# Unmasked attention: GpSimd makes both parts of the first bank's probabilities

### What is the reference?

```python
def attention(q_in, kv_in):                    # T = 1250, H = 8, HD = 64
    q = (q_in @ Wq.T + bq).reshape(B, T, H, HD) * HD ** (-0.5)
    k = (kv_in @ Wk.T + bk).reshape(B, T, H, HD)
    v = (kv_in @ Wv.T + bv).reshape(B, T, H, HD)
    att = softmax(einsum('bthd,bshd->bhts', q, k))   # the causal one masks first
    return einsum('bhts,bshd->bthd', att, v) @ out_w.T + out_b

spatial = attention(ln_s(x), ln_s(x))          # first, unmasked
temporal = ln_t(x) + causal(ln_t(x))           # second, causal
x = x + attention(spatial, temporal)           # third, unmasked
x = x + gelu(ln_m(x) @ w1.T + b1) @ w2.T + b2
```

### What was edited?

In both unmasked attentions, for every head but the last of the third attention, ScalarE writes the first bank's two chunks as plain float32 into one of two buffers `raw_top` (over the first 1008 columns of the projected queries, so it first waits until the queries of heads 0 and 1 are loaded). Once both passes of a group are there, GpSimd makes the high part from it (a copy) and then the low part (a subtraction), 125 x 504 each, between the pieces of the next head's splits. VectorE no longer makes the low part of that bank, the scores of pass n + 2 wait there for ScalarE's copy alone, and TensorE takes the two chunks last in a group's products, after a wait for GpSimd.

```diff
+        self.los = [[r for r in self.runs[n % self.S] if r[0] or not self.by_pool(n // self.S)]
+                    for n in range(self.N)]
...
+    def by_pool(self, head):
+        return not self.causal and (self.turn, head) != (2, H - 1)
...
-            for c in range(count):
+            order = list(range(count)) if self.causal else list(range(2, count)) + [0, 1]
+            for c in order:
...
+        def raw_top(m):
+            return F[0:P, 504 * (m % 2):504 * (m % 2) + 504]
...
+            def probs_top(K, m):
+                eng.wait_ge(A.hi, K.run(2 * m + 1, 0))
+                hi, lo = (probs(K, m, p, 0, 504) for p in range(2))
+                eng.tensor_copy(hi, raw_top(m)).then_inc(A.top, 1)
+                eng.wait_ge(A.top, K.tops0 + 2 * m + 1)
+                eng.tensor_tensor(lo, raw_top(m), hi.bitcast(F32), ALU.subtract).then_inc(A.top, 1)
+                eng.wait_ge(A.top, K.tops0 + 2 * m + 2)
+
+            def tops(K, head, *which):
+                if head >= 0 and K.by_pool(head):
+                    for g in which:
+                        probs_top(K, head * HG + g)

             def cut_outputs(K):
...
+                    tops(K, H - 1, *((1,), (2, 3))[k])

             def cut_heads(K):
...
+                        now = 2 * hp + b - 1
+                        tops(K, now, 0)          # then the queries' high part and two pieces of keys
...
+                            if part == 1:
+                                tops(K, now, 1)
                         hi_part(KS[b][0:64, :], KS[b][0:64, :].bitcast(F32)).then_inc(A.cut, 1)
+                        tops(K, now, 2)          # then the queries' low part and the values
...
-                    if hp:
-                        if hp == 1:
-                            eng.wait_ge(w_used, UNIT[("qo", "ut", "uc")[K.turn]])
-                        spread(K, hp - 1)
+                        tops(K, now, 3)
+                        if hp and b:
+                            if hp == 1:
+                                eng.wait_ge(w_used, UNIT[("qo", "ut", "uc")[K.turn]])
+                            spread(K, hp - 1)
+                        tops(K, now, 4)
                 u = UNIT[("qo", "ut", "uc")[K.turn]]
                 cut_units(u, u + ahead(K))
+                tops(K, H - 1, 0)
                 cut_outputs(K)
+                tops(K, H - 1, 4)
...  scores (TensorE)
-                            if n >= 2:
-                                eng.wait_ge(A.lo, K.run(n - 2, bank))
+                            if n >= 2 and bank == 0 and K.by_pool((n - 2) // K.S):
+                                eng.wait_ge(A.hi, K.run(n - 2, bank))
+                            elif n >= 2:
+                                eng.wait_ge(A.lo, K.lo(n - 2, bank))
...  values (TensorE)
+                    if c == 0 and K.by_pool(h):
+                        eng.wait_ge(A.top, K.tops0 + 2 * m + 2)
...  probs_hi (ScalarE)
-                        eng.activation(probs_run(K, n, 0, part, lo, hi),
+                        to = probs_run(K, n, 0, part, lo, hi)
+                        if bank == 0 and K.by_pool(n // K.S):
+                            to = (raw_top(m).rearrange("p (c s t) -> p c s t", s=2, t=P + 1)
+                                  [:, :, n % 2, 0:P])
+                        eng.activation(to,
...  attend (ScalarE)
+                if not K.causal:
+                    eng.wait_ge(A.qin0, K.qin0 + 64)
+                    eng.wait_ge(A.qin1, K.qin0 + 64)
...  probs_lo (VectorE)
-                    for bank, part, lo, hi in K.runs[n % K.S]:
+                    for bank, part, lo, hi in K.los[n]:
```

More of the change, by code:

```diff
@@ L120, in __init__ @@
         self.groups0 = (0, H * HG, H * HG + H * 3)[turn]
-        self.runs0 = 0
+        self.los = [[r for r in self.runs[n % self.S] if r[0] or not self.by_pool(n // self.S)]
+                    for n in range(self.N)]
+        self.lo_cum = [sum(len(r) for r in self.los[:n]) for n in range(self.N + 1)]
+        self.runs0 = self.los0 = 0
+        self.tops0 = (0, 0, 2 * H * HG)[turn]
         self.cuts0 = 13 * H * turn
@@ L124, in __init__ @@
         self.pairs0 = H // 2 * turn
+    def by_pool(self, head):
+        return not self.causal and (self.turn, head) != (2, H - 1)
     def after(self, other):
         self.runs0 = other.runs0 + H * other.cum[-1]
+        self.los0 = other.los0 + other.lo_cum[-1]
         return self
@@ L163, in run, with lo @@
         return self.runs0 + n // self.S * self.cum[-1] + self.cum[n % self.S] + upto
+    def lo(self, n, bank):
+        return self.los0 + self.lo_cum[n] + sum(1 for r in self.los[n] if r[0] <= bank)
     def group(self, m):
@@ L187, in chunks @@
         for at, (pair, offset, count) in enumerate(self.pairs_of(m)):
-            for c in range(count):
+            order = list(range(count)) if self.causal else list(range(2, count)) + [0, 1]
+            for c in order:
                 s = 1 if self.causal and c == count - 1 else 0
-                found.append((c, offset + 252 * c + 126 * s, 252 * at + 126 * s, 252 - 126 * s, c == 0, c == count - 1))
+                found.append((c, offset + 252 * c + 126 * s, 252 * at + 126 * s, 252 - 126 * s,
+                              c == order[0], c == order[-1]))
         return found
@@ L409, in gnn_ffn_program @@
               dict(g="ps a v", qk="a", v="ps v", u="a v t", uc="ps v", m1="a v t", m2="ps a v").items()}
-        A = Sems(sem, "att", "qin0 qin1 cut scores negmax exp tr hi lo pv inv ihi ilo bc bot post norm")
+        A = Sems(sem, "att", "qin0 qin1 cut scores negmax exp tr hi lo top pv inv ihi ilo bc bot post norm")
         KS_, KT_, KC_ = Attn(0, False), Attn(1, True), Attn(2, False)
@@ L1136, in values @@
                     last = 2 * m + 1 if not K.causal else h * K.S + min(2 * (m % 3) + 1, K.S - 1)
-                    eng.wait_ge(A.lo, K.run(last, 2))
+                    eng.wait_ge(A.lo, K.lo(last, 2))
                     if m >= 2:
```

### Where does the old version spend its time?

One profiled execution on the slowest core, in us unless ns is written; L12 is line 12 of the kernel. 1 busy time (PEld: TensorE's weight loads), 2 busy tenths in 40 slices (PEclk: granted clock), 3 DMA queues, 4 the chain that ended last, 5 costly groups with the idle time before them and its releaser, 6 DMA issues.

```text
span 1679.9 us, 26358 instructions
## 1 busy us (share of the span) xinstructions
PE 1587.7 (95%) x9714; PEld 1347.7 (80%) x9714; DVE 1127.5 (67%) x1815; ACT 877.5 (52%) x1737; POOL 739.2 (44%) x613
## 2 busy tenths in 40 slices
PE   3888999799999999999999999999999998899998
PEld 2567877688788888888789997878888887678877
DVE  7998727731888888840388885168888887844333
ACT  5894313420788778731277772158878774301100
POOL 3020225044446437143668774353546476632431
PEclk9999999899999999999999999999999999899999
DMA  4000022333111112051223313302111210110112
GB/s 102 20 27 2 26 78 66 118 143 68 31 32 32 31 32 63 2 222 37 62 62 63 75 69 106 80 1 56 37 32 32 59 66 19 39 38 26 50 32 66
DMA packets 37544, 92.40 MB, mean 55 GB/s; under 512 B 6895, under 2 KB 9413, under 8 KB 36784
## 3 DMA queue, kind: packets, MB, share of 16 engines
q1 hardware_dynamic: 37421, 90.78, 20.2%
HBM read 46.19 MB, written 13.86 MB: 36 GB/s over the span
## 4 chain that ended last, share of the span: by engine, by line
PE 80%; DVE 9%; ACT 5%; issue 3%; DMA 1%; POOL 1%; DVEq 0%; SPq 0%; ACTq 0%; POOLq 0%
PE ps L1147 14%; PE ps L1128 13%; PE ps L809 11%; PE ps L810 11%; PE ps L811 11%; PE ps L1113 8%; PE ps L1114 7%; PE ps L1163 1%; ACT F L1324 1%; ACT F L1427 1%; PE ps L1073 1%; ACT F L1436 1%; PE ps L1074 1%; PE ps L1008 1%; PE ps L1014 1%
## 5 line engine op out<-in xcount | busy, mean ns | idle before, releaser
L1337 ACT ACTIVATE R<-ps 125x500 fp32r<-125x500 f32 (+3 forms) x632 | 291.8, 508 | 146.6 <-PE ps L1128 145.1
L1998 DVE TENSOR_REDUCE TB<-ps 125x1 f32<-125x1250 f32 (+4 forms) x240 | 299.5, 1262 | 82.0 <-PE ps L1114 56.4
L634 POOL TENSOR_TENSOR w_hi<-w_raw,zero 128x512 fp32r<-128x512 f32 x95 | 104.4, 1099 | 522.9 <-PE ps L811 288.8
L2007 DVE TENSOR_TENSOR R<-ps,R 125x500 fp32r<-125x500 f32 (+3 forms) x632 | 323.9, 568 | 11.7 <-ACT R L1337 11.7
L1324 ACT ACTIVATE F<-ps,TB 125x1250 f32<-125x1250 f32 (+4 forms) x240 | 275.9, 1156 | 90.0 <-DVE TB L1998 90.0
L1147 PE MATMUL ps<-R 125*128 125x252 f32 (+1 forms) x2080 | 288.9, 286 | 2.3 <-DVE F L2050 2.3
L1128 PE MATMUL ps<-ident,F 125*125 125x125 f32 x2040 | 259.9, 275 | 8.3 <-ACT F L1324 7.4
L1147 PEld LDWEIGHTS ps<-R 125*128 125x128 f32 x2080 | 256.1, 189 | 2.6 <-DVE R L2007 1.6
L1128 PEld LDWEIGHTS ps<-ident,F 125*125 125x125 f32 x2040 | 239.5, 189 | 11.7 <-ACT F L1324 11.4
L1113 PE MATMUL ps<-R 128*125 128x512 f32 (+5 forms) x624 | 240.0, 385 | 4.9 <-DVE R L2007 3.7
L634 POOL TENSOR_TENSOR R<-R,zero 128x1250 fp32r<-128x1250 f32 (+1 forms) x48 | 108.8, 2267 | 262.1 <-DMA R<-F 257.8
(11 more groups left out here) (220 smaller groups left out, 2403.0 us busy)
## 6 DMA issues: line engine op xcount, KB each, us to landing
R<-F SPq DMA_DIRECT2D x96, 312.5 KB, 5.3
w_raw<-in_weights SPq DMA_DIRECT2D x91, 256.0 KB, 2.7
F<-in_weights SPq DMA_DIRECT2D x3, 1024.0 KB, 10.2
zt_d<-F SPq DMA_DIRECT2D x1, 2500.0 KB, 17.5
F<-zt_d SPq DMA_DIRECT2D x1, 2500.0 KB, 8.8
xt_d<-F SPq DMA_DIRECT2D x4, 625.0 KB, 3.3
qc_d<-F SPq DMA_DIRECT2D x4, 625.0 KB, 6.4
F<-xt_d SPq DMA_DIRECT2D x1, 2500.0 KB, 10.0
```

The lines of the kernel that those rows point to most:

```text
L634: return eng.tensor_tensor(to, a, zero[0:to.shape[0], :].to_broadcast(list(to.shape)), ALU.add)
L1337: eng.activation(probs_run(K, n, 0, part, lo, hi), ps[0:P, 3 * (n % 2) + bank, P * (lo - j0):P * (hi - j0)] .rearrange("p (c t) -> p c t", ...
L1998: ins = eng.tensor_reduce(out=ngm[0:P, 2 * (n % 2) + part:2 * (n % 2) + part + 1], in_=flat(n % 2)[0:P, at:at + P * blocks], op=ALU.max, a ...
L2007: eng.tensor_tensor(probs_run(K, n, 1, part, lo, hi), ps[0:P, 3 * (n % 2) + bank, P * (lo - j0):P * (hi - j0)] .rearrange("p (c t) -> p c ...
```

### How long did it take before?

| | value |
|---|---|
| median of 3 runs | 1682.36 us |
| profiled execution: time, span | 1681.67 us, 1679.9 us |
| mean granted clock of TensorE | 0.988 |
| busy: TensorE, VectorE, ScalarE, GpSimd | 95%, 67%, 52%, 44% |
| chain that ended last: TensorE, VectorE, ScalarE | 80%, 9%, 5% |
| 440 to 720 us, mean of a maximum (VectorE L1998) | 1459 ns |
| low part of a 4-chunk bank, of the 2-chunk bank (VectorE L2007) | 669, 408 ns |
| sum of a group's halves (VectorE L2024) | 406 ns |
| high part of a 4-chunk bank, of the 2-chunk bank (ScalarE L1337) | 588, 380 ns |
| exponentials and their read of the sum (ScalarE L1324) | 1310, 210 ns |

### Did it help?

Faster: a run takes 0.53% less time than it did.

The changed kernel takes 1671.76 us (median of 7 runs, 1670.01 to 1675.95) against 1681.19 us of the kernel before in its 7 runs: a ratio of 0.9947, with a 95% interval of 0.9937 to 0.9957 (the medians alone give 0.9944). It is 9.4 us faster by the medians, 7.2 to 10.6 us by that interval, where about 16 us were forecast. The profiled execution of the changed kernel took 1670.02 us (span 1668.2), 1.7 us under its median; that of the kernel before took 1681.67 us (span 1679.9).

The account below looks back on a forecast made before the run. In the unmasked attentions it took TensorE as nearly full, its scores waiting for VectorE's low parts; about 65 waiting passes in each attention, 130 less a few, at 0.13 us give about 16 us off: 1666 us, range 1659 to 1676.

Parts of the forecast that it names:

- What bounded a pass: Unmasked attentions: scores wait for VectorE's low parts, 0.13 us a pass; taking 0.41 us off VectorE cuts 3.52 to 3.39 us.
- ScalarE's cycle: Unmasked passes: ScalarE's copies, exponentials and read of the sum take about 3.35 us with waits, so no more gain.
- GpSimd's time a group: Unmasked attentions: GpSimd's new operations take about 2.1 us a group, scaled from 640-column operations to 504 columns.
- The feared case: GpSimd's new operations run twice as long, 39 us a head against 35; TensorE waits in 15 heads; about 1740 us; slower 0.07.
- Room for GpSimd: Within a head, GpSimd needs 26 us, or 31 with a spread of inverses, in 34 us.

### Why was the prediction right about the passes and wrong about GpSimd's room?

The change made the kernel 9.4 us faster (1681.19 to 1671.76 us). The forecast was 1666 us, with 1659 to 1676 as the range: the direction and the range hold, the size of the gain was put at about 16 us. The range had no term for the loss that came, so that it holds is partly luck.

**What bounded a pass: right.** The forecast read that TensorE lost 0.13 us in most passes because VectorE's low parts came too late for the next scores, and that taking 0.41 us off VectorE would bring a pass from 3.52 to about 3.39 us. The pass is now 3.40 us, and the two unmasked attentions are 7.3 and 7.4 us shorter from first to last scores, 14.7 us together. A kernel in which neither VectorE nor GpSimd made that low part (TensorE used the high part twice instead) also had passes of 3.40 us: the gain comes from what VectorE no longer does, and GpSimd's work beside the passes cost them nothing. One reading beside this was wrong. The forecast said that no more was to be had because ScalarE's cycle lay just under the new period. In the changed kernel ScalarE still waits for TensorE in the passes read (0.67 us before 563.90, 0.28 us before 567.31), while TensorE's weight loads go from scores to transposes to products and on to the next scores without a gap (562.17, 563.32, 564.41, 565.57 us): what is left in a pass is TensorE's own work. The Trainium skill, in Perfetto Trace Analysis, Optimizing Scalar/DVE Operations, warns that moving work between VectorE and GpSimd might not help, as they share a read port of SBUF. Within these passes no such cost shows: VectorE's maximum stayed at 1459 ns and its low part at 669 ns.

**GpSimd's time a group: right.** About 2.1 us were forecast, 0.60 + 1.28 us and a small gap were measured, and TensorE's products with the values never waited for GpSimd. The feared case, GpSimd falling behind within the heads and a time of 1740 us, did not come.

**Room for GpSimd: the step that failed.** The forecast set GpSimd's 26 to 31 us of work a head against a head of 34 us and stopped there. It did not look behind the last head of the third attention. There GpSimd's queue holds the splits of two outputs, nine residual rows of mostly 3.37 us each (values that GpSimd normalises and that VectorE needs only later) and only then two weight blocks that TensorE needs for the output projection. Before the change that queue was just in time: GpSimd reached the first of these weight blocks only 0.72 us before TensorE let it start. (TensorE's wait of 0.87 us for it is no lateness of the queue: with only six residual rows ahead of the block GpSimd stood idle for 5.79 us before it, and the wait was still 0.88 us.) A faster attention needs the block sooner, while GpSimd, with 35 new groups of 2 us in the seven heads of the third attention, comes later relative to TensorE. At that place TensorE was 18.2 us ahead of the trace before, GpSimd only 10.5, and TensorE waited 7.39 us instead of 0.87.

**The main cause of the missing gain is this backlog of GpSimd behind the third attention, and it is shown.** With the change in the first attention alone the kernel gained 7.05 us (1673.89 against 1680.94). With the change in the third alone it gained 1.8 us (1679.14), which is within the uncertainty, though that attention was 6.6 us shorter: the same wait of 7.39 us stood behind it. With GpSimd's new work left out the kernel took 1664.84 us and the wait was 0.87. And with all the work kept and seven instead of nine residual rows ahead of the weight block, it took 1666.14 us, the time that had been forecast.

**One theory of mine fell on the way.** That the late weight block alone was the loss is not so: with six residual rows ahead of it the wait fell to 0.88 us and the time stayed at 1671.77 us. GpSimd then idled for 5.79 us before the block and had four rows behind it, ahead of its first piece of the next normalisation; VectorE waited 4.52 us for that piece and TensorE 7.55 us for VectorE. GpSimd, being behind, held up whichever of its needed pieces stood last.

### What carries over to other kernels?

When work moves to an engine with idle time, sum its queue to the end of the stage and beyond, not for the repeating part alone, and look for the place where its idle time before a piece that another engine needs is smallest (0.72 us before the weight block here): that place pays first, and a gain elsewhere makes it pay more. How long the other engine already waits there says less (0.87 us here, and 0.88 with 5.79 us of idle time). Then check whether the engine that takes the work has deferrable pieces in front of urgent ones, and weigh the order by its idle time too: nine, seven and six residual rows ahead of the weight block gave 1671.76, 1666.14 and 1671.77 us.

### What did the runs show of the hardware that was not expected?

TensorE's long wait cost more after it had ended. The stretches around the 7.39 us that it waited for the weight block (columns: stretch, its us, busy us of PE, PEld, VectorE, ScalarE and GpSimd with their counts, granted clock of TensorE, DMA share, GB/s), in the changed kernel:

```profile
1385.20:1392.90 7.70, 0.36 (x2) 0.00 (x0) 2.15 (x3) 0.12 (x1) 7.54 (x6) 0.68 0.00 0
1392.90:1398.30 5.40, 5.34 (x13) 4.21 (x14) 0.00 (x0) 0.00 (x0) 5.24 (x4) 0.51 0.00 0
1398.30:1402.00 3.70, 3.70 (x18) 2.95 (x17) 2.40 (x5) 0.30 (x1) 0.28 (x1) 1.00 0.27 81
```

After the wait the granted clock was 0.51, the lower level of 1.2 GHz, and matmuls of 512 columns started 0.43 us apart (1393.51 to 1393.94); before the wait, at full clock, they were 0.23 us apart. Twelve of them took 12 x 0.20 = 2.4 us longer. The Trainium skill, in TensorE: Matmul & The Clock Gate, The HAM clock gate, says that an idle TensorE falls to 1.2 GHz and gives 426.7 ns for 512 columns there; the trace agrees, with 0.43 us. VectorE's first row behind them began 9.8 us earlier than before the change (1399.16 against 1408.99), where TensorE had begun the block 11.6 us earlier. At the end of the kernel the lead was 11.7 us again. Most of that came back a little later, when the kernel before paid in its turn: after a wait of 2.08 us its TensorE had a granted clock of 0.63 (1419.4 to 1424.0), while the changed kernel, after a wait of 2.11 us at the same place, kept 1.00 (1409.6 to 1414.0). Behind that wait TensorE's lead was 9.8 us (1419.50 against 1409.67), behind the next one 11.3 us (1428.46 against 1417.18). So not every wait costs this.

GpSimd's operations grow beside VectorE's. The low part of a weight block took 1.26 us while VectorE was idle (1391.55 in the changed kernel), and 2.37 us in the run with seven residual rows ahead of it (start at 1386.53), while VectorE subtracted two SBUF tensors, as it did in the kernel before (2.37 us at 1402.09). The Trainium skill names such a contention in its GPSIMD Engine Reference, Specifications: GpSimd's SBUF interfaces are shared with VectorE, with contention when VectorE has two SBUF inputs. The trace agrees, with 2.37 against 1.26 us. It lengthened the backlog too: the nine residual rows took 34.1 us in the changed kernel (1356.34 to 1390.43) and 32.2 us before (1368.10 to 1400.25), as two more of their operations fell beside such subtractions of VectorE (2.09 us for 1.29 at 1383.81, 3.25 us for 2.08 at 1385.88).
